# Six transformer stages on one core: every engine's order from a list placement in place of one slot table

**Trace summary.** How to read it: one execution, slowest core, us unless ns; L and a number is a source line. 1 busy time by engine, 2 the same in 40 slices (tenths; PEclk the granted TensorE clock), 3 DMA queues, 4 the chain that set the end, 5 groups by cost and what they waited for, 6 DMA issues and landing times.

```text
span 1864.5 us, 34805 instructions
## 1 busy us (share of the span) xinstructions
PE 1211.9 (65%) x13248; PEld 921.5 (49%) x13248; DVE 877.7 (47%) x2020; ACT 869.1 (47%) x2195; POOL 707.2 (38%) x798
## 2 busy tenths in 40 slices
PE   3777767766777776657567887455545465555688
PEld 3555545544554554445446776343434344444467
DVE  2665555554655543544444454444434444333443
ACT  2344344443434432333233555565555666565554
POOL 1554444544554432323323122444444443333311
PEclk7888788888887856877777999566666666666699
DMA  5344434433443322222224112565655655445410
GB/s 195 51 78 80 82 80 73 85 76 74 84 85 71 71 43 59 48 46 49 57 47 74 55 48 52 107 114 111 110 103 107 113 101 105 100 95 91 96 40 24
DMA packets 445686, 148.31 MB, mean 80 GB/s; under 512 B 408848, under 2 KB 442960, under 8 KB 445520
## 3 DMA queue, kind: packets, MB, share of 16 engines
q1 hardware_dynamic: 445520, 146.08, 39.0%
HBM read 32.77 MB, written 12.58 MB: 24 GB/s over the span
## 4 chain that ended last, share of the span: by engine, by line
PE 41%; ACT 21%; DVE 19%; issue 10%; DMA 4%; POOL 2%; SPq 2%; ACTq 0%; DVEq 0%; POOLq 0%
PE ps_j L1084 17%; ACT prob L802 10%; PE ps_j L1286 9%; DVE rawmax L1020 6%; PE ps_s L1218 5%; PE ps_s L1235 4%; PE ps_o L1258 4%; ACT phl L811 3%; DVE osb L1037 2%; POOL phl L659 2%; DVE negmax L1025 1%; DVE oT L1047 1%; ACT t L835 1%; ACT oT L821 1%; DVE xhat L921 1%
## 5 line engine op out<-in xcount | busy, mean ns | idle before, releaser
L659 POOL TENSOR_TENSOR phl<-prob,phl 128x512 f16<-128x512 f32 (+1 forms) x384 | 435.0, 1142 | 756.3 <-ACT phl L811 755.7
L802 ACT ACTIVATE prob<-ps_s,negmax 128x256 f32<-128x256 f32 (+1 forms) x1024 | 337.4, 427 | 630.8 <-DVE negmax L1025 630.1
L1084 PE MATMUL ps_j<-hT,wsplit 128*128 128x256 f16 x2208 | 366.1, 337 | 154.1 <-DVE oT L1047 84.6
L1084 PEld LDWEIGHTS ps_j<-hT,wsplit 128*128 128x128 f16 x2208 | 253.8, 119 | 257.8 <-DVE oT L1047 95.8
L1020 DVE TENSOR_REDUCE rawmax<-ps_s 128x2 f32<-128x512 f32 (+1 forms) x384 | 254.9, 670 | 246.5 <-PE ps_s L1235 184.0
L811 ACT ACTIVATE phl<-prob 128x512 f16<-128x512 f32 (+1 forms) x384 | 237.7, 644 | 0.0
L1258 PE MATMUL ps_o<-vaug,probT 128*128 128x65 f16 (+3 forms) x4608 | 178.7, 189 | 42.9 <-DMA probT<-phl 42.8
L1258 PEld LDWEIGHTS ps_o<-vaug,probT 128*128 128x128 f16 (+1 forms) x4608 | 169.7, 103 | 73.1 <-DMA probT<-phl 45.8
L1286 PE MATMUL ps_j<-wsplit,oT 128*128 128x256 f16 x1344 | 180.7, 301 | 28.7 <-DVE oT L1047 27.5
L1268 PE MATMUL ps_j<-ident,osb 128*128 128x128 f32 x320 | 81.4, 344 | 169.0 <-DVE osb L1037 74.8
L1286 PEld LDWEIGHTS ps_j<-wsplit,oT 128*128 128x128 f16 x1344 | 142.3, 107 | 59.8 <-DVE oT L1047 30.7
(11 more groups left out here) (107 smaller groups left out, 1474.4 us busy)
## 6 DMA issues: line engine op xcount, KB each, us to landing
probT<-phl SPq DMA_TRANSPOSE x384, 3.1
x_after_sa<-yt SPq DMA_DIRECT2D x16, 256.0 KB, 2.5
xt<-x_after_sa SPq DMA_DIRECT2D x16, 256.0 KB, 3.0
x_after_ca<-yt SPq DMA_DIRECT2D x16, 256.0 KB, 2.4
xt<-x_after_ca SPq DMA_DIRECT2D x16, 256.0 KB, 2.7
xt<-in_x SPq DMA_DIRECT2D x8, 256.0 KB, 3.1
wload<-in_L_xcond_sa_wkv SPq DMA_DIRECT2D x4, 512.0 KB, 3.8
x_after_ff<-yt SPq DMA_DIRECT2D x8, 256.0 KB, 2.1
```

What stands on the lines that cost most here:

```text
L659: g.tensor_tensor(view(phl[s % NPH][:, LO, :]), prob[s % NE][:, 0:st.UN * st.NK].rearrange("p (u n) -> p u n", u=st.UN), view(phl[s % NPH] ...
L802: last = a.activation(prob[s % NE][:, c], ps_s[i % 4][:, c], ACT.Exp, bias=negmax[s // 2 % 2][:, s % 2, u:u + 1])
L1084: last = te.matmul(ps_out, lhsT(a_, k, r), rhs(b_, k, r), start=(n == 0), stop=(n == len(todo) - 1))
```

**Starting point.**

- median of 3 runs: 1871.05 us (1867.3 to 1874.35)
- profiled execution: 1866.26 us, span 1864.5 us
- busy: PE (TensorE) / PEld (its weight loads): 1211.9 us (65%) / 921.5 us (49%)
- busy: DVE (VectorE) / ACT (ScalarE) / POOL (GpSimd): 877.7 us (47%) / 869.1 us (47%) / 707.2 us (38%)
- granted TensorE clock, mean: 0.768 of full speed
- chain that ended last, by engine: PE 41%, ACT 21%, DVE 19%, issue 10%, DMA 4%

**Task.**

```python
def block0(x, cond, context):                 # rope, MID = 1024
    h = adaln(x, cond, ln1)                   # layer norm, gain and shift from cond @ weights
    x = attn(h, h, sa_wq, sa_wkv, sa_wo, sa_bo) + x
    h = adaln(x, cond, ln1)
    x = attn(h, ln(context), ca_wq, ca_wkv, ca_wo, ca_bo) + x
    h = adaln(x, cond, ln2)
    return gelu(h @ ff_w1 + ff_b1) @ ff_w2 + ff_b2 + x   # 256 -> 1024 -> 256
def block1(x, c, text):                       # no rope, MID = 256
    sh_msa, sc_msa, sh_x, sc_x, sh_mlp, sc_mlp = split(silu(c) @ W_ada + b_ada, 6)
    x = x + attend(modulate(ln(x), sh_msa, sc_msa) @ W_qkv + b_qkv) @ W_proj + b_proj
    ctx = text @ W_ctx + b_ctx
    x = x + attend(modulate(ln(x), sh_x, sc_x) @ W_q, ctx @ W_k, ctx @ W_v) @ W_out + b_out
    return x + gelu(modulate(ln(x), sh_mlp, sc_mlp) @ W_fc1 + b_fc1) @ W_fc2 + b_fc2
def attend(q, k, v): return softmax(q @ k.T * DH ** -0.5) @ v    # per head
```

**Modification.**

`Plan` no longer builds slots. Each step is a key (engine, kind, batch, index) with the steps it has to come after (data, and the buffer it overwrites). `remaining` works out the longest chain of lengths behind each step from a table of durations; `run` then places the steps one by one on five engine clocks: of the steps of an engine that could start within `PATIENCE` (0.2 us) of the earliest, the one with the lowest rank, which is its slot times 2.4 us less its remaining chain. Each engine walks its own list, `plan.order[engine]`. The `ps_j` bank is the one that is free first in the placement, not the next in turn. The output projection `WO` is cut into 2 or 4 parts between which other steps of TensorE may stand, the maximum's scaling (`N`) and the first V eviction (`V_raw`) are steps of their own, and the modulation's later products become eight jobs (`MOD`) whose weights no longer lie in the `qk` buffer. Semaphores that two kinds of steps shared are parted and some waits are added where the common order had implied them. The arithmetic, the tiles and the number of matmuls stay; `UN` has the same values as before.

```diff
--- before.py
+++ after.py
-EARLY_CHUNKS = 4
+QK = 8
+PATIENCE = 0.2
...
-        for n in sorted(self.slots):
-            slot = self.slots[n]
-            first = ("S", "OUT", "M", "E", "H") if any(x[0] == "S" for x in slot) else ("M", "E", "H", "OUT")
-            for kind in ("W",) + first + ("JOB", "AV", "NO", "REST"):
-                self.items += [x for x in slot if self.kind(x[0]) == kind]
-        self.count()
...
-    def at(self, n, what, t, i=0):
-        self.slots.setdefault(n, []).append((what, t, i))
-    def job(self, n, what, t, i=0):
-        self.at(n, what, t, i)
-        self.at(n + 1, what + "_out", t, i)
...
-            for q in range(st.NQ):
-                self.at(o + 4 * q, "S", t, q)
-                for j in range(4):
-                    self.at(o + 4 * q + j, "M", t, 4 * q + j)
-                    self.at(o + 4 * q + j // 2 * 2 + 1, "E", t, 4 * q + j)
-                    self.at(o + 4 * q + j + 1, "H", t, 4 * q + j)
...
+JOBS = ("LNT", "CT", "CP", "Q", "K", "V", "OT", "F1", "WO", "MOD")
+MODS = 8
 TAIL = 7
+SLOT_US = 2.4
...
+def length(eng, what, st, i):
+    att = st.att
+    rope, cross = att and st.rope, att and st.cross
+    return {
+        "SP": lambda: {"LD": 0.5, "WL": 1.0, "ST": 0.4, "H": 1.26},
+        "PE": lambda: {"LNT": 0.5, "CT": 0.3, "CP": 0.65, "Q": 1.35, "K": 0.65 if cross and not rope else 1.35,
+                       "V": 0.65 if cross and not rope else 1.35, "OT": 0.3, "F1": 1.35, "MOD": 1.7,
+                       "WO": 1.35 if rope or not att else 0.7, "S": {64: (2.0, 3.4), 16: (1.0, 1.7)}[st.DH][cross]
+                       if att else 0, "AV": (0.5 if cross else 0.95) if rope else 1.5},
+        "DVE": lambda: {"W": 1.4, "LN": 1.3, "LX": 1.1, "CN": 0.6, "CX": 0.5, "LNT_out": 0.7, "CT_out": 0.6,
+                        "CP_out": 0.45, "Q_out": 1.4, "K_out": 1.4, "V_raw": 0.85,
+                        "V_out": 1.5 if att and st.vbias else 0.7 if rope else 0.45, "M": 0.68, "N": 0.2,
+                        "NO": 0.7 if rope else 0.8, "OT_out": 0.42, "F1_out": 0.75, "WO_out": 0.7,
+                        "MOD_out": 0.5, "COEF": 0.9},
+        "ACT": lambda: {"W": 1.07, "LNT_out": 1.85, "CT_out": 1.5, "CP_out": 1.15, "Q_out": 0.95,
+                        "K_out": 1.7 if cross else 2.4, "V_out": 0.85 if att and st.vbias else 0.6 if rope else 0.45,
+                        "E": 1.4 if cross else 0.85, "H": 0.63, "OT_out": 0.4, "F1_out": 1.6},
+        "POOL": lambda: {"LN": 1.0, "CN": 0.75, "XB": 1.3, "Q_out": 1.46, "K_out": 1.46, "H": 1.16},
+    }[eng]()[what]
+LANDS = {"LD": 2.6, "WL": 4.0, "ST": 2.2, "H": 2.0}
...
+    def add(self, eng, what, t, i, prio, *after):
+        key = (eng, what, t, i)
+        before = self.last.get((eng, what))
+        self.last[eng, what] = key
+        self.steps[key] = (prio, [x for x in after if x] + [before] * (before is not None))
...
+            ready = []
+            qk = "POOL" if st.rope else "ACT"
+            for q in range(st.NQ):
+                n, s0 = o + 4 * q, self.set_at[G, 4 * q]
+                self.add("PE", "S", t, q, n - 3, (qk, "Q_out", t, st.groups(q)[-1] if st.rope else 0),
+                         (qk, "K_out", t, q if st.rope else 0),
+                         *[("ACT", "E") + self.sets[s] for s in range(max(0, s0 - 4), s0)])
+                for j in range(4):
+                    s, i = s0 + j, 4 * q + j
+                    self.add("DVE", "M", t, i, n + j - 3, ("PE", "S", t, q))
+                    if s % 2:
+                        self.add("DVE", "N", t, i, n + j - 3, ("DVE", "M", t, i))
+                for j in range(4):
+                    s, i = s0 + j, 4 * q + j
+                    self.add("ACT", "E", t, i, n + j - 3, ("DVE", "N", t, i | 1),
+                             ("POOL", "H") + self.sets[s - 3] if s >= 3 else None)
+                    self.add("ACT", "H", t, i, n + j, ("ACT", "E", t, i),
+                             ("SP", "H") + self.sets[s - 4] if s >= 4 else None)
+                    self.add("POOL", "H", t, i, n + j, ("ACT", "H", t, i))
+                    self.add("SP", "H", t, i, n + j - 9, ("POOL", "H", t, i),
+                             ("PE", "AV") + self.set_read[s - 8] if s >= 8 else None)
...
+        for part in range(self.parts(st)):
+            self.add("PE", "WO", t, part, last + 1, w8, *ready)
+        self.add("DVE", "WO_out", t, 0, last + 2, ("PE", "WO", t, self.parts(st) - 1), ("POOL", "XB", t, 0))
+        self.add("SP", "ST", t, 0, last + 2, ("DVE", "WO_out", t, 0))
...
+    def remaining(self):
+        users = {}
+        for key, (_prio, after) in self.steps.items():
+            for x in set(after):
+                users.setdefault(x, []).append(key)
+        self.tail, left = {}, {key: len(users.get(key, [])) for key in self.steps}
+        ready = [key for key in self.steps if not left[key]]
+        while ready:
+            key = ready.pop()
+            eng, what, t, i = key
+            lands = LANDS[what] if eng == "SP" else 0.15
+            d = length(eng, what, t if isinstance(t, Stage) else t.st, i)
+            self.tail[key] = d + max([self.tail[u] + (0 if u[:2] == ("SP", what) else lands)
+                                      for u in users.get(key, [])] or [lands])
+            for x in set(self.steps[key][1]):
+                left[x] -= 1
+                if not left[x]:
+                    ready.append(x)
+        for key, (prio, after) in self.steps.items():
+            self.steps[key] = (prio * SLOT_US - self.tail[key], after)
+    def run(self):
+        order = {eng: [] for eng in ("SP", "PE", "DVE", "ACT", "POOL")}
+        clock = dict.fromkeys(order, 0.0)
+        done, issued, waiting, users = {}, {}, {}, {}
+        heads = {eng: [] for eng in order}
+        for key, (prio, after) in self.steps.items():
+            assert all(x in self.steps for x in after), (key[:2], [x[:2] for x in after if x not in self.steps])
+            waiting[key] = len(set(after))
+            for x in set(after):
+                users.setdefault(x, []).append(key)
+            if not after:
+                heads[key[0]].append(key)
+        held, self.bank, self.bank_before = [None, None], {}, {}
+        self.qk_at, self.qk_of, ropes = {}, [], []
+        self.slot_last = {}
+        for t, q in self.quads:
+            for (what, G, i), e in self.pairs(t, q):
+                self.slot_last[what, G, i, e] = (t, q)
+        def start(key):
+            eng, what, t, i = key
+            at = 0.0
+            for x in self.steps[key][1]:
+                at = max(at, issued[x] if x[0] == eng == "SP" and x[1] == what else done[x] + (0.0 if x[0] == eng else 0.15))
+            if eng == "PE" and what in JOBS and not (what == "WO" and i):
+                free = [0.0 if h is None else done[h] + 0.15 if h in done else None for h in held]
+                free = [f for f in free if f is not None]
+                if not free:
+                    return None
+                at = max(at, min(free))
+                own = lambda x: x in done or x == key or (x[1] in (what, what + "_raw", what + "_out") and x[2] is t
+                                                          and all(own(y) for y in self.steps[x][1]))
+                if not own(self.evicted(what, t, i)):
+                    return None
+                if what in ("Q", "K"):
+                    for n in range(len(self.qk_of), len(self.qk_of) + (2 if what == "K" and t.st.vbias else 1)):
+                        r = self.slot_last.get(self.qk_of[n - QK]) if n >= QK else None
+                        if r and ("PE", "S") + r not in done:
+                            return None
+            if what in ("Q_out", "K_out") and eng == self.made_by(what[0], t, i)[0]:
+                for e in range(2 if what == "K_out" and t.st.vbias else 1):
+                    n = self.qk_at[what[0], t.G, i] + e - QK
+                    r = self.slot_last.get(self.qk_of[n]) if n >= 0 else None
+                    if r:
+                        at = max(at, done["PE", "S", r[0], r[1]] + 0.15)
+            if eng == "DVE" and what in ("Q_out", "K_out") and len(ropes) >= 2:
+                w, t_, i_ = ropes[-2]
+                if ("POOL", w, t_, i_) not in done:
+                    return None
+                at = max(at, done["POOL", w, t_, i_] + 0.15)
+            return at
+        left = len(self.steps)
+        while left:
+            best = None
+            for eng in order:
+                found = []
+                for key in heads[eng]:
+                    at = start(key)
+                    if at is not None:
+                        found.append((max(at, clock[eng]), self.steps[key][0], key))
+                if found:
+                    first = min(f[0] for f in found) + PATIENCE
+                    pick = min((f for f in found if f[0] <= first), key=lambda f: (f[1], f[0]))
+                    if best is None or pick[0] < best[0]:
```

(131 more changed lines are left out.)

450 lines of the change are left out of this document (257 added, 193 removed).

**Effect.** The kernel now needs 23.0% less time.

The new kernel takes 1441.35 us (median, 1434.92 to 1444.68) against 1871.92 us (1867.3 to 1874.35) of the kernel before in the same session: a ratio of 0.7698, 95% interval [0.7667, 0.7729], 431 us less. The prediction was 1640 us with a range of 1510 to 1770; the direction was right, the size little more than half. The profiled execution of the new kernel has a span of 1433.2 us.

The account below looks back on a forecast made before the run. The prediction took the order of steps, not any engine, to bound the kernel: 1871 us less 230 (120, 30 and 80 by stretch, the last 114 us unchanged) gives about 1640 us, 8 times in 10 between 1510 and 1770 us.

Parts of the forecast that it names:

- No engine bounds it, the order does: Whole kernel: no engine bounds it; in the first stage TensorE works 103.5 of 150 us, VectorE 82, GpSimd 70.
- the term of each stage: Gain as a share of idle time: 120 us from 35 to 800 us, 30 to 1200, 80 to 1750, then none.
- the share was foreseen well, 83%: From 35 to 800 us: TensorE's busy share rises from about 70% to 83%, 765 us become about 645.
- the stretch from 800 to 1200 us: Fewer parallel chains and feed-forward already dense: 400 us become some 370, less 30.
- the second self-attention and what follows (1200 to 1750 us): ScalarE, waiting for maxima between bursts of exp, goes from 59% to 69%: 550 us become 470, less 80.
- The last 114 us: End of the kernel: dense, 94 us of TensorE at a clock of 0.97, so they stay.
- The wait that it named first: First stage: each 14.6 us quad waits 3.15 us, both banks holding transposed outputs, the next projection behind their eviction.
- The discount for lengths that differ from the table: Whole kernel: step lengths that differ from the table, with slower transposes, keep it from the full gain; no separate size.
- The transposes: 1200 to 1750 us: their hold on the DMA engines rises from 0.61 to about 0.7, lengthening their landing.
- The way to the other side: Fixed order with lengths off: one more 0.5 us wait in each of 96 quads gives 1920 us; slower: chance 0.06.

**Why the prediction was right in direction and wrong in size.**

**The main cause.** The change took 431 us, 1872 to 1441, because the old table let steps stand in their engines' queues behind steps that weren't ready, in a ring through three engines: scores, maxima, exps, eviction of transposed outputs, next projections and next scores. ScalarE waited 630 us for maxima and TensorE 277 us for evictions and 123 us for exps; in the new kernel these are 145, 49 and 40 us. Moving only the evictions ahead of the exps in the old table gave 58 us, moving only the maxima and exps earlier gave 96 us, and both together gave 237 us of the 431, with every other line of the old kernel left as it was. The order of these few kinds of steps is thus shown to be over half of it.

The last 193 us (1635 to 1441) are shown only in part. With every length in the placement set to 1.0 us the new kernel took 1578 us instead of 1441 (one run), so lengths near the real ones matter. Taking the two banks in turn cost about 41 us and the output projection in one piece some 11 us. No run parts placement by time from the earlier slots that came with it.

**No engine bounds it, the order does: right.** The work of the others stayed (VectorE 878 and 872 us, ScalarE 869 and 891 us), and TensorE's idle time went from 653 to 325 us.

**The step that failed: the term of each stage was mis-sized,** as a share of idle time on top of a fixed amount of work. With its 30 us for 800 to 1200 us spread evenly, the prediction gave the first two attentions some 140 us, the first feed-forward and the two attentions behind it some 90, and the last feed-forward none. They fell by 266, 150 and 15 us.
- First, the work of TensorE was taken as fixed. It fell from 1212 to 1108 us, with the same matmuls, at a granted clock of 0.857 instead of 0.768. In the first self-attention the share was foreseen well, 83% against a measured 80%, but closing gaps paid twice: the clock rose with it from 0.83 to 0.92. With the 339 us of work of before, a share of 80% would make 422 us of this stretch; it took 360, of which some 14 us (an estimate by the mean of its matmuls) are 137 matmuls that had run ahead of it. The mean of a projection's matmul fell from 337 to 293 ns; one group of 24 took 4.92 us at a granted clock of 0.52 before, and 2.79 us at 1.00 in the new kernel. TensorE's clock has two levels, 1.2 and 2.4 GHz, so a mean of 0.83 is a mix of the two. The Trainium skill, page "TensorE: Matmul & The Clock Gate", Part 1, says that "the default state is throttled, and activity releases the throttle"; the traces agree, with 1.00 in the dense feed-forward, where TensorE was busy 86% of the time, and 0.63 in the second self-attention, where it was 52%. The busy share alone doesn't settle the clock, as the last section shows.
- Second, the stretch from 800 to 1200 us was given only 30 us, with the argument that it has fewer parallel chains. More than half of it is the first cross-attention, which fell from 418 to 240 us, the largest gain of any stage. The waits there were of the same kind as in the first self-attention and as dense: TensorE waited 98 of 418 us for evictions of transposed outputs (111 of 482 there), ScalarE 165 us for maxima (216 there). Moving evictions, maxima and exps in the old table brought this stage to 328 us, with all its matmuls in it (2951). In the new kernel 553 matmuls have moved ahead of it, but that isn't what its gain hangs on: with the remaining chain left out of the rank it took 250 us with 2878 matmuls of its 2947.
- Third, the second self-attention and what follows (1200 to 1750 us) were given 80 us by raising ScalarE's share from 59% to 69%. It rose to 79%. The two attentions there gave 118 and 55 us, of which the feed-forward ahead of them, where part of their work now runs, gave 23 back.
- The last 114 us were said to stay. The last feed-forward took 86 instead of 101 us, at a clock near 1.0 both times.

**The wait that it named first was real, but not the one that gives the time by itself.** It named the banks held by transposed outputs. With only the evictions moved ahead, TensorE's wait for them stayed at 229 of 277 us; ScalarE now stood 167 us instead of 55 with an eviction whose matmul wasn't done, and TensorE's wait for the exps rose from 123 to 185 us. The maxima it named for the second self-attention alone. Of the 630 us of waits for them 147 lie there, 216 in the first self-attention from its second batch on, 165 and 63 in the two cross-attentions. The total of one wait did not say what a change aimed at it alone would give.

**The discount for lengths that differ from the table was not needed.** The placement computes an end of its own when the kernel is built: 1467 us for the new kernel, and the chip took 1441; 1414 us with the remaining chain left out of the rank, and the chip took 1374. With every length 1.0 us the kernel lost 137 us, and even so 294 us were left of the gain.

**The transposes were judged right in kind.** The DMA engines' share rose from 0.59 to 0.75 in the second self-attention, more than the 0.7 that was named, and the landing of a transpose from 3.1 to 3.3 us; TensorE waits 64 us for them instead of 43.

**The way to the other side,** a step at the head of a queue before its input is there, exists in the new kernel too: ScalarE waits 113 us for matmuls of transposed outputs, 55 before, and 203 with every length 1.0 us. With these waits in it the kernel is still 431 us faster. The rank has a loss of its own: with the remaining chain left out of it the kernel took 1374 us, 67 us less, so the "longest remaining chain first" of the change is a loss inside the gain. The first batch then ends at 120 instead of 183 us, which is most of the 92 us that the first self-attention gains by it; why the chain sets the first batch back was not looked into.

**What to carry to other kernels.**

Where no engine is near full (TensorE, the busiest, had 65% here) and every engine walks one table, look for the step at the head of a queue that waits while ready work stands behind it, and follow it round through all engines before pricing it: here one swap gave 58 us, another 96, both 237. Placing steps by when they can start, with durations read from a trace, did better than any order by hand that was tried (1441 against 1635 us); test the tie rule on the chip as well, since the plausible one lost 67 us. And when gaps of TensorE close, don't count its own work as fixed: where the mean clock was 0.83 and 0.76 it rose to 0.92 and 0.91, though in the second self-attention it went only from 0.63 to 0.69.

**What the runs showed of the hardware that was not expected.**

The same 13248 matmuls keep TensorE busy for quite different times, and the mean granted clock goes with them: 1212 us at a clock of 0.768 (1866 us of run), 1185 at 0.791 (the old table with evictions ahead of exps), 1144 at 0.816 (with maxima and exps earlier as well), 1108 at 0.857 (the new kernel), 1082 at 0.863 (with the remaining chain left out of its rank). Busy time times clock lies between 922 and 962 us in all ten traces; the highest is the run with every length 1.0 us (1171 us at 0.822).

The busy share of a stretch alone doesn't give its clock. The first 148 us of the kernel before and the first 145 of the one with evictions, maxima and exps moved both hold 91 us of TensorE's work, at 0.82 and 0.96. In the second self-attention the clock hardly moved, 0.63 to 0.69, though the share rose from 52% to 68%; the first cross-attention of before had 0.76 at the same 68%. What parts these stretches was not found. In the second self-attention TensorE still works in bursts, with 42 waits for the DMA transposes (36 us).
